# Edges ranked two tiles in a pass, and attention's second pass beside the degrees

## The diff under test

Two tiles, 2q and 2q+1, are ranked in one pass. Each edge gets a key; ScalarE makes a mask that is 1 for an edge of the first tile of the pair and 1024 for one of the second, so one scan counts both in one number, and one predicated copy keeps it. The last column gives the counts of both tiles. Every five pairs VectorE works out the starts of ten tiles, GpSimd multiplies the identity by them (four 128x128 diagonals of f16 for each pair, in one operation), and TensorE adds the starts by products of the diagonals with the masks. The two ranks are unpacked and put into `pos` after the loop, and the table is made after that. The count of each tile by itself is dropped. Attention's second pass (`project`, `split`, `sum`) leaves `rank_edges` and runs in `place`, a pair of tiles ahead, between the degree products; its last products come after the degrees. ScalarE makes 18 loop columns of a pair where it made 22. Masks now lie in ten buffers.

```diff
-LOOP = 64
-BY_ACT = 22
-assert FULL < EC and 1 << SHIFT == P and GRP == 1 and TILES <= LOOP and SLOTS_EVEN % BATCH == 0 and DEG * PAIRS >= EC
+LOOP, NO_TILE = 64, 56
+BY_ACT = 18
...
     def project(self, pe, t):
-        if t == 0:
-            pe.wait_ge(self.s_negated, 1)
-            pe.wait_ge(self.s_preset, 5)
-            pe.wait_ge(self.s_kept, TILES)
-        if t >= 2:
-            pe.wait_ge(self.s_split, 2 * (t - 1))
+        if t >= 4:
+            pe.wait_ge(self.s_split, 2 * (t - 3))
         for c in range(KD):
-            pe.matmul(self.k.bank[4 + t % 2][:, 0:D].rearrange("p (a n) -> p a n", a=2), self.xT(t, c),
+            pe.matmul(self.k.bank[t % 4][:, 0:D].rearrange("p (a n) -> p a n", a=2), self.xT(t, c),
                       self.k.Wqkv[:, c, 1:3, :], start=c == 0, stop=False)
-        pe.matmul(self.k.bank[4 + t % 2][:, 0:P], self.ones, self.negmax, start=False, stop=True
+        pe.matmul(self.k.bank[t % 4][:, 0:P], self.ones, self.negmax, start=False, stop=True
...
+            for i in range(PAIRS):
+                placing.loops_by_scalar(act, i)
+                for t in k.context.pair(i):
+                    k.context.split(act, t)
+            placing.root(act)
...
+            for t in k.context.pair(0):
+                k.context.project(pe, t)
+            for i in range(PAIRS):
+                for t in k.context.pair(i + 1):
+                    k.context.project(pe, t)
+                placing.degree_products(pe, i)
+                for t in k.context.pair(i):
+                    k.context.sum(pe, t)
...
-            dve.reciprocal(krec, k.bank[6][:, P:P + 1]).then_inc(s_norm, 1)
-
             for i in range(PAIRS):
                 placing.degree_hots(dve, i)
                 placing.loops_by_vector(dve, i)
             placing.invert(dve)
+            dve.wait_ge(k.context.s_summed, TILES)
+            dve.reciprocal(krec, k.bank[6][:, P:P + 1]).then_inc(s_norm, 1)
...
+    wide = (EC + 1) // 2
+    cut = wide
+    mask = [k.work[:, 2752 + i * wide:2752 + (i + 1) * wide].bitcast(F16)[:, 0:EC] for i in range(8)]
+    mask += [k.edge[8].bitcast(F16)[:, i * EC:(i + 1) * EC] for i in range(2)]
+    zeros = k.edge[7].bitcast(F16)[:, 0:EC]
+    first, second = (k.edge[7].bitcast(U16)[:, i * EC:(i + 1) * EC] for i in range(2))
+    odd = k.stage[:, 512:512 + EC]
+    diag = [k.stage[:, 256 * i:256 * i + 256].bitcast(F16).rearrange("p (a n) -> p a n", a=4) for i in range(2)]
+    limbs = k.wts[:, 7 * EC + 64:7 * EC + 64 + 4 * PAIRS]
...
+                if q % GROUP == 0:
+                    pool.wait_ge(s_limb, q // GROUP + 1)
+                if q >= 2:
+                    pool.wait_ge(s_start, q - 1)
+                pool.tensor_tensor(diag[q % 2], k.ident[:, :].rearrange("p (a n) -> p a n", a=1).to_broadcast([P, 4, P]),
+                                   limbs[:, 4 * q:4 * q + 4].rearrange("p (n a) -> p n a", a=1).to_broadcast([P, 4, P]),
+                                   ALU.mult).then_inc(s_diag, 1)
...
+            def count_group(g):
+
+                c, t = slice(GROUP * g, GROUP * (g + 1)), tiles_of(g)
+                link(dve.tensor_copy(fini[:, c], fin[:, c]))
+                link(dve.tensor_scalar(peri[:, t.start:t.stop:2], fini[:, c], RADIX - 1, None, ALU.bitwise_and))
+                link(dve.tensor_scalar(peri[:, t.start + 1:t.stop:2], fini[:, c], 10, None, ALU.logical_shift_right))
+                dve.tensor_copy(per[:, t], peri[:, t]).then_inc(s_per, 1)
+
+            def start_group(g):
+
+                t = tiles_of(g)
+                dve.wait_ge(s_tot, g + 1)
+                link(dve.tensor_scalar(needi[:, t], k.bank[7][:, 16:16 + 2 * GROUP], GRP * P - 1.0, None, ALU.add))
+                link(dve.tensor_scalar(needi[:, t], needi[:, t], SHIFT + GRP.bit_length() - 1, None, ALU.logical_shift_right))
+                link(dve.tensor_copy(groups[:, t], needi[:, t]))
+                link(dve.tensor_tensor_scan(ends[:, t], groups[:, t], zrow[:, 0:2 * GROUP],
+                                            ends[:, t.start - 1:t.start] if g else 0.0, ALU.add, ALU.add))
+                link(dve.tensor_tensor(start[:, t], ends[:, t], groups[:, t], ALU.subtract))
+                link(dve.scalar_tensor_tensor(out=start[:, t], in0=start[:, t], scalar=float(GRP * P), in1=k.bank[7][:, 0:2 * GROUP],
+                                              op0=ALU.mult, op1=ALU.add))
+                link(dve.tensor_copy(starti[:, t], start[:, t]))
+                link(dve.tensor_scalar(needi[:, t], starti[:, t], LOW - 1, None, ALU.bitwise_and))
+                link(dve.tensor_scalar(starti[:, t], starti[:, t], 11, None, ALU.logical_shift_right))
+                link(dve.tensor_copy(limbs[:, 2 * t.start:2 * t.stop:2], needi[:, t]))
+                dve.tensor_scalar(limbs[:, 2 * t.start + 1:2 * t.stop:2], starti[:, t], -float(BIAS), float(LOW), ALU.add, ALU.mult
+                                  ).then_inc(s_limb, 1)
...
+            link(dve.scalar_tensor_tensor(out=key, in0=hi, scalar=2.0, in1=count[0], op0=ALU.mult, op1=ALU.subtract))
+            dve.drain().then_inc(s_tab, 1)
...
-            junk = (tmp.bitcast(F32), count[1])
-
-            for b in range(TILES):
-                if b >= 2:
-                    dve.wait_ge(s_per, b - 1)
-                dve.tensor_scalar(junk[b % 2], hi, k.iota[0:EP, b:b + 1], None, ALU.is_equal, ALU.add,
-                                  accum_out=per[:, b:b + 1]).then_inc(s_per, 1)
-                if b >= 10 and (b - 10) % 3 == 0 and (b - 10) // 3 < context.BLOCKS:
-                    context.reduce(dve, (b - 10) // 3)
...
+                s = q % 2
+                dve.wait_ge(s_mask, q + 1)
+                if q >= 2:
+                    dve.wait_ge(s_pos, 2 * (q - 1))
+                dve.tensor_tensor_scan(count[s], mask[q % 10], zeros, 0.0, ALU.add, ALU.add).then_inc(s_count, 1)
+                dve.wait_ge(s_count, q + 1)
+                if q >= 1:
+                    dve.wait_ge(s_pos, 2 * q)
+                dve.copy_predicated(packs, mask[q % 10].bitcast(U16), count[s]).then_inc(s_pos, 1)
+                dve.tensor_copy(fin[:, q:q + 1], count[s][:, EC - 1:EC]).then_inc(s_pos, 1)
+                if q % 2 == 0 and q >= 4:
+                    context.reduce(dve, (q - 4) // 2)
+                if q % GROUP == 0 and q > 0:
+                    start_group(q // GROUP - 1)
+                if q % GROUP == GROUP - 1:
+                    dve.wait_ge(s_pos, 2 * (q + 1))
+                    count_group(q // GROUP)
+            for q in range(11, context.BLOCKS):
+                context.reduce(dve, q)
             context.maximum(dve)
-            dve.wait_ge(s_tot, 1)
-
...
+            start_group(PAIRS // GROUP - 1)
+
+            link(dve.tensor_copy(tmp, key))
+            link(dve.tensor_scalar(tmp, tmp, 1, None, ALU.bitwise_and))
+            link(dve.tensor_copy(odd, tmp))
+            link(dve.scalar_tensor_tensor(out=first, in0=key, scalar=2.0 * TILES, in1=odd, op0=ALU.is_lt, op1=ALU.is_gt))
+            link(dve.scalar_tensor_tensor(out=second, in0=key, scalar=2.0 * TILES, in1=odd, op0=ALU.is_lt, op1=ALU.mult))
+            link(dve.tensor_copy(tmp, packs))
+            link(dve.tensor_scalar(spot, tmp, RADIX - 1, None, ALU.bitwise_and))
+            link(dve.tensor_scalar(away[0], spot, BIAS * LOW - 1.0, None, ALU.add))
+            link(dve.tensor_scalar(spot, tmp, 10, None, ALU.logical_shift_right))
+            link(dve.tensor_scalar(away[1], spot, BIAS * LOW - 1.0, None, ALU.add))
+            dve.wait_ge(s_start, PAIRS)
+            for i, (at, end) in enumerate(((0, cut), (cut, EC))):
+                link(dve.tensor_tensor(count[0][:, at:end], k.bank[i][:, 0:end - at], away[0][:, at:end], ALU.add))
+                link(dve.scalar_tensor_tensor(out=count[1][:, at:end], in0=k.bank[2 + i][:, 0:end - at], scalar=1.0 / RADIX,
+                                              in1=away[1][:, at:end], op0=ALU.mult, op1=ALU.add))
             dve.wait_ge(context.s_preset, 1)
-            for b in range(TILES):
-                s = b % 2
-                dve.wait_ge(s_mask, b + 1)
-                if b >= 2:
-                    dve.wait_ge(s_pos, b - 1)
-                dve.tensor_tensor_scan(count[s], mask[s], zeros, start[0:EP, b:b + 1], ALU.add, ALU.add).then_inc(s_count, 1)
-                dve.wait_ge(s_count, b + 1)
-                if b >= 1:
-                    dve.wait_ge(s_pos, b)
-                dve.copy_predicated(pos, mask[s], count[s]).then_inc(s_pos, 1)
-            dve.wait_ge(s_pos, TILES)
+            link(dve.copy_predicated(pos, first, count[0]))
+            link(dve.copy_predicated(pos, second, count[1]))
...
-            def distance(b):
-                s = b % 2
-                if b >= 2:
-                    act.wait_ge(s_mask, b - 1)
-                act.activation(away[s], hi, ACT.Abs, scale=-1.0, bias=k.iota[0:EP, b:b + 1]).then_inc(s_away, 1)
-
-            def find(b):
```

(188 more changed lines are left out.)

12 lines of the change are left out of this document (8 added, 4 removed).

## The program it belongs to

```python
def _gcn_prep(edge_index, n_nodes):
    loop = arange(n_nodes)
    row, col = concatenate([edge_index[0], loop]), concatenate([edge_index[1], loop])
    deg = segment_sum(ones_like(row), row)
    dinv = rsqrt(deg)
    norm = dinv[row] * dinv[col]
def _gcn_conv(x, W, b, row, col, norm):
    return segment_sum((x @ W)[col] * norm[:, None], row) + b
# xn = layernorm(x); edge_index = [src, dst]
h = relu(conv(xn, W1)); h = relu(conv(h, W2)); h = relu(conv(h, W3)); gnn = h @ Wfc + bfc
# attention: k = softmax over the nodes of xn Wk; v = xn Wv; q = xn Wq * 32 ** -0.5
context = einsum('bhld,bhle->bhde', k, v)
mix = einsum('bhde,bhld->bhle', context, q) @ W_out + b_out
x = x + gnn + mix
x = x + ffn(layernorm(x))       # router, top 2 of 8 experts, gelu
```

## Where the time went without the edit

| | |
|---|---|
| median of three runs | 4569.55 us (4566.81 to 4571.29) |
| the profiled execution, its own time | 4569.48 us |
| its span | 4567.7 us |
| TensorE busy | 3729.1 us, 82% |
| VectorE busy | 2817.2 us, 62% |
| ScalarE busy | 2185.2 us, 48% |
| GpSimd busy | 2937.3 us, 64% |
| `rank_edges` | 67.7 to 304.9 us of the span |
| `place` | 305.4 to 860.9 us of the span |

### Profiler output for the unedited kernel

One profiled execution on the slowest core, in us unless ns is written; L12 is line 12 of the kernel. 1 busy time (PEld: TensorE's weight loads), 2 busy tenths in 40 slices (PEclk: granted clock), 3 DMA queues, 4 the chain that ended last, 5 costly groups with the idle time before them and its releaser, 6 DMA issues. The chain is left out here.

```text
span 4567.7 us, 75262 instructions
## 1 busy us (share of the span) xinstructions
PE 3729.1 (82%) x12439; PEld 1913.5 (42%) x12440; DVE 2817.2 (62%) x5303; ACT 2185.2 (48%) x5907; POOL 2937.3 (64%) x3081
## 2 busy tenths in 40 slices
PE   2653699787778878789999999889999989779993
PEld 1433344344444444333333333333443343346662
DVE  6999888644444444466666666566666666554444
ACT  1567799644444454344444444345455445322231
POOL 0027777577777777577777777577777777544441
PEclk9665799889999999999999999999999999879997
DMA  2000100244444444477777777677777787621115
GB/s 82 1 1 1 57 0 0 78 125 131 133 131 129 132 133 129 133 218 221 222 224 221 221 222 220 179 215 222 221 220 223 222 256 221 185 73 61 60 60 188
DMA packets 274192, 658.93 MB, mean 144 GB/s; under 512 B 62107, under 2 KB 116314, under 8 KB 274108
## 3 DMA queue, kind: packets, MB, share of 16 engines
q0 software_dynamic: 191264, 556.55, 41.6%
q1 hardware_dynamic: 72048, 90.33, 5.8%
q10 hardware_dynamic: 10796, 11.14, 0.7%
HBM read 592.93 MB, written 65.78 MB: 144 GB/s over the span
## 5 line engine op out<-in xcount | busy, mean ns | idle before, releaser
L1242 POOL DMA_INDIRECT sb_work<-feats,sb_index x2424 | 2305.5, 951 | 817.2 <-issue 670.8
L1328 PE MATMUL bank<-sb_work 128*128 128x512 f32 (+1 forms) x4848 | 2080.7, 552 | 279.7 <-DMA sb_work<-feats,sb_index 238.3
L1267 DVE TENSOR_TENSOR sb_acc<-sb_acc,bank 128x512 f32 (+1 forms) x2424 | 1448.6, 598 | 1079.0 <-PE bank L1328 722.8
L1328 PEld LDWEIGHTS bank<-sb_work 128*128 128x128 f32 x4848 | 853.2, 196 | 1316.6 <-DVE sb_acc L1267 613.4
L1375 ACT ACTIVATE sb_work<-sb_iota,sb_slot_row 128x128 f32<-128x128 f32 x2424 | 770.0, 388 | 261.7 <-PE bank L1328 253.3
L1359 ACT ACTIVATE sb_index<-sb_slot_dst 128x8 int32 (+1 forms) x306 | 61.1, 202 | 1062.7 <-PE bank L1328 1052.7
L789 POOL DMA_INDIRECT slots<-sb_work x410 | 398.5, 972 | 130.0 <-issue 121.9
L1062 PE MATMUL bank<-sb_wts,sb_stage 128*128 128x512 f32 (+1 forms) x1176 | 450.9, 527 | 2.2 <-ACT sb_stage L1031 2.2
L1378 ACT ACTIVATE sb_work<-sb_work,sb_ones 128x512 f32<-128x512 f32 x606 | 437.4, 722 | 19.7
L758 PE MATMUL bank<-sb_work 128*128 128x440 f16 x1700 | 330.3, 351 | 33.6 <-DVE sb_work L725 20.0
L1062 PEld LDWEIGHTS bank<-sb_wts,sb_stage 128*128 128x128 f32 x1176 | 226.7, 193 | 202.0 <-issue 187.8
(11 more groups left out here) (267 smaller groups left out, 3202.6 us busy)
## 6 DMA issues: line engine op xcount, KB each, us to landing
sb_work<-feats,sb_index POOLq DMA_INDIRECT x2424, 3.6
feats<-sb_acc SPq DMA_DIRECT2D x98, 256.0 KB, 3.5
sb_work<-results SPq DMA_DIRECT2D x6, 1792.0 KB, 16.8
slots<-sb_work POOLq DMA_INDIRECT x410
feats<-sb_acc SPq DMA_DIRECT2D x1, 6272.0 KB, 22.1
resid<-sb_mixing SPq DMA_DIRECT2D x49, 128.0 KB, 2.1
sb_stage<-resid SPq DMA_DIRECT2D x49, 128.0 KB
y_rows<-sb_wts SPq DMA_DIRECT2D x49, 128.0 KB
```

The costliest lines, as they stand in the source:

```text
L1242: pool.indirect_dma_start(out=self.ring[:, s, 0:self.width], out_offset=None, in_=k.feats[self.layer][:, :], in_offset=bass.IndirectOffset ...
L1267: dve.tensor_tensor(k.acc[:, bass.ds(t, 1), 0:self.width], k.acc[:, bass.ds(t, 1), 0:self.width], k.bank[j % self.BANKS][:, 0:self.width]. ...
L1328: pe.matmul(k.bank[j % self.BANKS][:, 0:self.width], self.hot[:, j, :], self.ring[:, j, 0:self.width], start=True, stop=True).then_inc(sel ...
```

## A guess before measuring

VectorE was taken to set the pace before the first gather: 121 us leave it and 40 us are added, so ranking ends 81 us earlier. With 7 us added back, 4569.5 - 81 + 7 = 4495 us; range 4480 to 4522.

## Timing with the edit

The edit saved 0.93% of the run time.

| | before | after |
|---|---|---|
| median | 4568.34 us (4566.81 to 4571.29) | 4527.1 us (4523.19 to 4528.75) |
| ratio, 95% interval | | 0.9907 (0.9895 to 0.992) |
| span of the profiled execution | 4567.7 us | 4526.8 us |

A forecast was written before the change was run, and what follows sets the result against it.

The forecast's parts named there:

- 81 were forecast: Ranking, before the first gather: 121 us leave VectorE and 40 us are added, so it ends 81 us earlier.
- 7 were allowed: Degree stage: 6 us for VectorE's larger share of loops and 1 us for attention's pass, 7 us in the sum.
- stages which the change doesn't touch keep their time: From the first gather to the end: the forecast sum held no term for any change there.
- a wait of 5 us at the end of the ranking: After the ranking loop: waiting for the last diagonals and products, 5 us by estimate.
- the additions in the ranking: Ranking: start arithmetic 12 us, copies and counts 8, keys and memsets 3, unpacking 7, reads and copies 5, wait 5; 40 us.
- The 121 us that leave VectorE: Ranking: 49 dropped counts give back 49 us, 24 fewer scan and copy pairs 72 us.
- Attention beside the degrees: Degree stage: projections and sums on TensorE, 3.1 us a pair, nearly hidden beside the degree products; 1 us allowed.
- VectorE's larger share of the loops: Degree stage: 16 loop columns on VectorE instead of 12, 0.26 us more a pair, 6 us over 24 pairs.
- The strongest way to the other side: Degree stage: TensorE, working in order, sets 11 us a pair, giving back 90 us, ending at 4585 us; slower 0.03.
- The scatter stayed hidden: Scatter, starting when ranking ends: done about 15 us before the load of the slots, so it stays hidden.

## Afterwards

### Why the prediction was right in its direction and wrong in its size

Forecast were 74 us less, 4495 us, with 4480 to 4522 as range. Measured were 41 us less, 4527.1 us. The direction and its reason hold. Three terms were off: ranking gave back 62.5 us where 81 were forecast, the stages behind the first gather lost 20.6 us where nothing was forecast, and the block between them cost 1.1 us where 7 were allowed.

**The main cause of the gain** is the ranking in 25 passes instead of 49 without separate counts. It ended 62.5 us earlier (242.9 us of the span, 305.45 before), and moving attention's pass alone, the other half of the change, changed nothing (4567.74 us for 4567.68).

**The step that failed first: that stages which the change doesn't touch keep their time.** The sum had no term for them, and from the first gather to the end the kernel lost 20.6 us. The cause is the operation by which the change makes its diagonals, an elementwise product of two tensors on GpSimd. Before, GpSimd ran its first such product behind the last gather (at 4008 us of the span); now it ran one at 103 us, and the median gather took 953 ns instead of 946. GpSimd issues 2,424 gathers back to back on the path that sets the end, so 7 ns each are 17 us, and summed the gathers grew by 19.8 us. It is shown from both sides: 25 such products put into idle time of the kernel before cost 19 us (4586.91 for 4567.68), one alone cost 20 us (4585.55 for 4565.75), 25 memsets in their place nothing (4565.6); and the changed kernel without any, its diagonals made by ScalarE, went from the first gather to the end in 3704.0 us, like the kernel before (3704.3), where the changed kernel took 3724.9. The prediction had priced the diagonals as part of a wait of 5 us at the end of the ranking; their larger price lay behind the ranking, in the gathers.

**The step that failed second: the additions in the ranking, 40 us by estimate, came out at about 58.** The 121 us that leave VectorE were right (49 counts and 24 pairs of a scan and a predicated copy are absent), so with 62.5 us gained, some 58 came in. Two things were too small or missing.

The first is contention. One predicated copy took 1.10 us alone and 1.75 beside GpSimd's products. Against the kernel with its diagonals on ScalarE, the 25 copies took 7.1 us more (34.6 for 27.5), the 25 scans 2.6 more (50.0 for 47.4), and five edge-wide operations behind the loop 3.7 more (6.7 for 3.0). With the diagonals on ScalarE ranking ended 10.1 us earlier; of the 13.4 us the rest was taken back by longer waits for masks (15.9 us) and for the last products (3.5 us for 1.3).

The second is order. The scans waited 12.3 us for masks, 3.3 in the kernel before. ScalarE makes the masks between copies of transposed tiles, and the transposes stood on TensorE behind products with the diagonals and key projections. At times the projection itself waited for VectorE to empty the one bank of the keys (26.2 us of waits on TensorE). That bank alone is not the cause: with the diagonals on ScalarE it cost TensorE 8.6 us, 7.7 of them before the first product with a diagonal, and the waits for masks were 15.9 us. TensorE's granted clock was also lower in the loop, 0.83 against 0.91 with the diagonals on ScalarE. All this is read from the waits; no run took the order away, so how the 12.3 us divide stays open. The prediction took the loop's rate from VectorE's durations alone and did not follow the work through four engines.

On the contention the Trainium skill agrees: "GPSIMD Engine Reference", section "Specifications", has GpSimd's SBUF interfaces as shared with VectorE, with contention against VectorE instructions with two SBUF inputs or in a 2-port perf mode. By that page of the Trainium skill the predicated copy, which reads two inputs from SBUF, had to be expected to slow down beside the diagonals, and the trace has it: 1.10 us alone, 1.75 beside them. The introduction of the same page of the Trainium skill calls GpSimd the wrong choice for ordinary elementwise arithmetic. Here ScalarE in its place gave 28.6 us (4498.48 against 4527.1), by what GpSimd's products did to the gathers and to VectorE; the products themselves took 1.04 us each when nothing ran beside them.

**Attention beside the degrees: hidden, as forecast, and cheaper than the 7 us allowed.** The block took 548.1 us to the load of the slots for 547.0. Of the 6 us forecast for VectorE's larger share of the loops 5 came, but only in its busy time: its loops went from 0.77 to 0.97 us a pair, but with 18 loops instead of 22 ScalarE was done 0.9 us sooner, and VectorE's short waits for TensorE (about 0.2 us at every second pair) were gone. TensorE's extra work did not pace the stage, and its granted clock rose with it:

```profile
305.00:492.00 187.00, 75.55 (x840) 69.18 (x841) 177.55 (x76) 129.83 (x555) 140.71 (x147) 0.57 0.02 1
```

```profile
243.00:430.00 187.00, 132.08 (x1171) 105.20 (x1172) 181.23 (x75) 121.94 (x551) 141.88 (x144) 0.85 0.02 2
```

These are the same 187 us of degrees before and after: the stretch, then busy us of TensorE, its weight loads, VectorE, ScalarE and GpSimd, and the granted clock, 0.57 and then 0.85 of 2.4 GHz on average. Busy 76 us of 187, TensorE was mostly granted the lower of its two levels (1.2 GHz); busy 132 us, mostly the upper. The pass that took 76.7 us of matmuls before took 60.7 here. The strongest way to the other side that was named, TensorE pacing this stage at 11 us a pair, did not happen. It was not far off, though: with the durations that the same matmuls had in the kernel before (16 us more for the projections, 19 for the degree products, 13 for the sums) TensorE would have been busy about 180 of the 187 us, by estimate.

**The scatter stayed hidden:** its last DMA started 9.6 us ahead of the load of the slots, with 16.7 before. The room shrank by 7 us because the 410 scatters became slower as well (mean 990 ns for 972). Both halves of the change have a part in that: with one product added to the kernel before the mean was 983 ns, with attention's pass moved alone 982.

### What to carry to other kernels

Price an operation that is new to an engine by what it does to that engine's other work too. Here one elementwise product on GpSimd made its later gathers 7 ns longer in the median, 17 us over 2,424 of them, and such products slowed VectorE beside them; the same diagonals on ScalarE left the kernel at 4498.48 us instead of 4527.1. After a change in one stage, compare the unchanged stages first: an equal shift of a row's minimum and median there, with the same count and data, is a reason to ask what the engine has run before. And where four engines hand work round in a loop, follow one piece of work through all four, in the order in which each engine takes it up, before taking the rate from the busiest engine's durations.

### What the runs showed of the hardware that was not expected

- After one elementwise product of two tensors on GpSimd (128x512 to f16, 1.04 us, at the start of the execution), its gathers take 949 ns at the least and 953 in the median instead of 942 and 946, to the last one more than three milliseconds later, and its scatters 963 and 967 instead of 954 and 958. 25 products do no more than one, and 25 memsets do nothing. The copies of 128x82 words, memsets, index rows and masks by index (iota, affine_select) that GpSimd makes in all these kernels ahead of the gathers do not do it either. The 105 reads and 105 writes by indirect DMA in the experts, which come after seven other products in every kernel, do not differ (967 and 1016 or 1017 ns in the median, with and without the added product). What state this is, whether other elementwise operations enter it, and what would leave it, stays open; no run here tells.
- Predicated copies of 128x835 beside that product took 1.75 us instead of 1.10, scans up to 2.67 instead of 1.90, casts and scalar operations on int32 of that size 1.31 instead of 0.60; the products themselves took 1.04 us alone and up to 2.56 beside VectorE.
